# Attention B scored twice: once for the row maxima, once with the keys on partitions

**Profiler page.** One profiled execution on the slowest core, in us unless ns is written; L12 is line 12 of the kernel. 1 busy time (PEld: TensorE's weight loads), 2 busy tenths in 40 slices (PEclk: granted clock), 3 DMA queues, 4 the chain that ended last, 5 costly groups with the idle time before them and its releaser, 6 DMA issues.

```text
span 1114.0 us, 21303 instructions
## 1 busy us (share of the span) xinstructions
PE 1024.6 (92%) x7264; PEld 592.6 (53%) x7264; DVE 857.2 (77%) x1853; ACT 682.2 (61%) x1513; POOL 600.9 (54%) x680
## 2 busy tenths in 40 slices
PE   1688999999999999999999996879878999998998
PEld 1245555555555555555555553445546666665554
DVE  4777887877777877777778886778678999997654
ACT  2166665665666666666656654433678999997231
POOL 3668876886786777677777731446541211121111
PEclk9999999999999999999999999989998999999999
DMA  8065366465554647635735643000000000000002
GB/s 271 31 170 138 74 183 141 101 153 131 130 128 123 170 85 147 174 72 134 185 107 88 165 131 89 1 1 1 1 1 1 1 1 1 1 1 1 1 1 76
DMA packets 180274, 95.05 MB, mean 85 GB/s; under 512 B 168288, under 2 KB 169056, under 8 KB 175584
## 3 DMA queue, kind: packets, MB, share of 16 engines
q1 hardware_dynamic: 170832, 50.85, 21.5%
q10 hardware_dynamic: 9360, 43.01, 11.9%
HBM read 49.64 MB, written 2.26 MB: 47 GB/s over the span
## 4 chain that ended last, share of the span: by engine, by line
PE 66%; issue 14%; DVE 8%; POOL 6%; ACT 4%; DMA 1%; POOLq 1%; SPq 0%; DVEq 0%; ACTq 0%
PE bank L941 15%; PE bank L943 15%; PE bank L942 15%; PE bank L1022 3%; PE bank L1024 3%; PE bank L1023 3%; POOL shift L631 3%; PE bank L1043 3%; PE bank L1045 3%; PE bank L1044 3%; DVE xn L1379 2%; PE bank L1025 1%; PE bank L951 1%; POOL rq L616 1%; PE bank L1133 1%
## 5 line engine op out<-in xcount | busy, mean ns | idle before, releaser
L485 POOL TENSOR_TENSOR rt<-rt 128x512 f32<-128x512 f32 x80 | 100.9, 1265 | 157.5 <-DVE rt L1456 157.5
L1496 DVE SCALAR_TENSOR_TENSOR bw_hi<-bank,rden,bw_hi 128x128 f16<-128x128 f32 (+3 forms) x256 | 123.2, 543 | 60.3 <-ACT bw_hi L719 60.3
L699 ACT ACTIVATE prob<-bank,shift,c_score_b 128x128 f32<-128x128 f32 (+3 forms) x256 | 145.7, 631 | 14.6 <-POOL shift L631 14.0
L688 ACT ACTIVATE bank<-bank,shift,c_score 128x128 f32<-128x128 f32 (+3 forms) x256 | 147.2, 604 | 2.1
L719 ACT ACTIVATE bw_hi<-bank,rden 128x128 f16<-128x128 f32 (+3 forms) x256 | 114.0, 529 | 32.8 <-DVE rden L1489 32.8
L1470 DVE TENSOR_REDUCE smax<-bank 128x1 f32<-128x512 f32 (+3 forms) x256 | 109.1, 481 | 26.2 <-PE bank L1025 24.7
L631 POOL TENSOR_TENSOR shift<-smax,c_score_b 128x1 f32<-128x1 f32 (+1 forms) x192 | 36.6, 191 | 158.4 <-DVE smax L1480 152.2
L1480 DVE TENSOR_REDUCE smax<-bank 128x1 f32<-128x128 f32 (+3 forms) x256 | 108.5, 483 | 13.3 <-PE bank L1244 12.3
L683 ACT ACTIVATE shift<-smax,c_score 128x4 f32<-128x4 f32 x64 | 19.0, 297 | 158.7 <-DVE smax L1470 158.7
L941 PE MATMUL bank<-xt,wq_hi 128*128 128x512 f16 x256 | 98.1, 383 | 3.5 <-DVE rt L1456 2.2
L1274 PE MATMUL bank<-ident,prob 128*128 128x128 f32 x640 | 98.3, 285 | 0.5 <-DVE ptb L1797 0.5
(11 more groups left out here) (218 smaller groups left out, 2846.0 us busy)
## 6 DMA issues: line engine op xcount, KB each, us to landing
qcode<-in_q_codes ACTq DMA_DIRECT2D x8, 1024.0 KB, 5.0
qscale<-scales_q ACTq DMA_DIRECT2D x7, 1024.0 KB, 7.4
ocode<-in_o_codes ACTq DMA_DIRECT2D x7, 1024.0 KB, 4.8
oscale<-scales_o ACTq DMA_DIRECT2D x7, 1024.0 KB, 8.4
kvcode<-in_k_codes ACTq DMA_DIRECT2D x8, 256.0 KB, 7.8
kvcode<-in_v_codes ACTq DMA_DIRECT2D x8, 256.0 KB, 8.2
x<-in_x SPq DMA_DIRECT2D x2, 1024.0 KB, 7.1
out<-x SPq DMA_DIRECT2D x8, 256.0 KB, 2.0
```

Source lines behind the costliest of these rows:

```text
L688: act.activation(a_rows(i, s), a_rows(i, s), ACT.Exp, bias=shift[:, s % 2, c:c + 1], scale=c_score[:, 0:1], accum_out=bank[3][:, SUMS_AT + ...
L699: act.activation(prob[:, i2, S_OFF[i]:S_OFF[i] + w], bank[bk][:, o:o + w], ACT.Exp, bias=shift[:, i2, c:c + 1], scale=score[:, 0:1]).then_ ...
L1496: dve.scalar_tensor_tensor(out=p_row[:, s % 2, LO_AT[i]:LO_AT[i] + P_STEP * i + 1:P_STEP], in0=turned_back(i, s), scalar=rden[:, s % 2, c: ...
```

**Timings so far.**

- time, median of 3 runs: 1115.89 us (1115.05 to 1116.77)
- the profiled execution: 1116.15 us, its span 1114.0 us
- TensorE matmul busy: 1024.6 us (92%)
- VectorE busy: 857.2 us (77%)
- ScalarE busy: 682.2 us (61%)
- GpSimd busy: 600.9 us (54%)
- mean granted TensorE clock: 0.982
- chain that ended last, by engine: PE 66%, issue 14%, DVE 8%, POOL 6%, ACT 4%

**Computes.**

```python
q = (resid @ Wq).reshape(B, T, 32, 16).transpose(0, 2, 1, 3)
k = (resid @ Wk).reshape(B, T, 8, 16).transpose(0, 2, 1, 3)
v = (resid @ Wv).reshape(B, T, 8, 16).transpose(0, 2, 1, 3)
q = q * cos + _rotate_half(q) * sin
k = k * cos + _rotate_half(k) * sin
qg = q.reshape(B, 8, 4, T, 16)
att = jnp.einsum('bhgqd,bhkd->bhgqk', qg, k) / math.sqrt(16)
att = jnp.where(causal, att, -jnp.inf)
probs = jax.nn.softmax(att, axis=-1)
ctx = jnp.einsum('bhgqk,bhkd->bhgqd', probs, v)
out = ctx.reshape(B, 32, T, 16).transpose(0, 2, 1, 3).reshape(B, T, 512) @ Wo
```

**Change tried.** Scores are computed twice. First as before, with queries on partitions, for the maxima only: the two heads of a pair use the lower and the upper 64 partitions, the keys are no longer padded, and VectorE reduces the two banks of a pair in one instruction. GpSimd splits the maxima of a set (four heads of one batch) into three bfloat16 terms, TensorE turns them, and VectorE copies them out. Then the scores come again with keys on partitions; a matmul of a constant selector with the turned maxima subtracts the maxima inside PSUM, a third matmul adds the mask, and ScalarE's exponential, which has no shift any more, writes to the place from which the product with the values reads. Three banks (4, 6, 7) pass between TensorE and ScalarE. The turns of the probabilities, the copies of the turned blocks and the shifts on GpSimd are gone. The maxima run one to two sets ahead of the exponentials; the loops on ScalarE, VectorE and GpSimd are unrolled.

```diff
-            def b_transposes(n, i, i2, first, awaited):
...
-                    mm = pe.transpose(bank[B_PT_BANK[piece]][:, o:o + P],
-                                      prob[:, i2, S_OFF[i] + kt * P:S_OFF[i] + (kt + 1) * P], ident[:])
...
+            def b_scores(q, c, i):
+                j, b = q // 2, q % 2
+                at = STEP_AT[q, c, i]
+                if at >= 2:
+                    pe.wait_ge(bs_read, at - 1)
+                tiles = ((2, P), (0, 0)) if i == 2 else ((i, 0),)
+                for ti, o in tiles:
+                    for f in range(2):
+                        rows = slice(f * P // 2, (f + 1) * P // 2)
+                        pe.matmul(bank[2 * (at % 2) + f][:, o:o + (ti + 1) * P],
+                                  qt_b[rows, 2 * j + c, b * S + ti * P:b * S + (ti + 1) * P],
+                                  kt_b[rows, j, b * S:b * S + (ti + 1) * P], start=True, stop=False)
+                    for f in range(2):
+                        mm = pe.matmul(bank[2 * (at % 2) + f][:, o + ti * P:o + (ti + 1) * P], ident_b[:], mask_b[:],
+                                       start=False, stop=True)
                 mm.then_inc(bs_ps, 1)
+            def b_turn_max(q):
...
+                for i in range(ST):
+                    mm = pe.matmul(bank[2 * (at % 2)][:, i * P:(i + 1) * P], m_stack[:, i], ident_b[:], start=True,
+                                   stop=True)
...
+            def key_scores(q, c, f, kt, out_ap):
+                j, b = q // 2, q % 2
+                rows = slice(f * P // 2, (f + 1) * P // 2)
+                pe.matmul(out_ap, kt_b[rows, j, b * S + kt * P:b * S + (kt + 1) * P],
+                          qt_b[rows, 2 * j + c, b * S + kt * P:(b + 1) * S], start=True, stop=False)
+            def less_max(q, c, f, kt, out_ap):
+                rows = slice(f * P // 2, (f + 1) * P // 2)
+                pe.matmul(out_ap, sel[rows, c * P:(c + 1) * P], m_turned[rows, q % 2, kt * P:S], start=False, stop=False)
+            def future(out_ap):
+                return pe.matmul(out_ap, mask_b[:], ident_b[:], start=False, stop=True)
+            def b_keys(q, step):
+                load = LOADS * q + 2 * step
+                heads = range(2)
+                out_at = [key_bank(load + f) for f in heads]
+                if load >= 2:
+                    pe.wait_ge(bexp, load - 1)
+                if step == 4:
+                    pieces = ((0, 2, 0), (1, 2, 2 * P))
+                else:
+                    c = step // 2
+                    pieces = ((c, 1, 0), (c, 3, 3 * P)) if step % 2 else ((c, 0, 0),)
+                for c, kt, o in pieces:
+                    for f in heads:
+                        key_scores(q, c, f, kt, out_at[f][:, o:o + S - kt * P])
+                    if step == 0:
+                        pe.wait_ge(bs_read, STEP_AT[q, "max", 0] + 1)
+                    for f in heads:
+                        less_max(q, c, f, kt, out_at[f][:, o:o + S - kt * P])
+                    for f in heads:
+                        mm = future(out_at[f][:, o:o + P])
+                        if (c, kt, o) == pieces[-1]:
+                            mm.then_inc(bk_ps, 1)
...
+            for q in range(-1, SETS + 2):
...
+                if here:
+                    b_keys(q, 0)
+                if ahead:
+                    b_scores(q + 1, 1, 3)
+                if here:
+                    b_keys(q, 1)
+                if q >= 2:
+                    b_ctx_turn(q - 2)
+                if ahead:
+                    b_scores(q + 1, 1, 2)
+                    b_scores(q + 1, 1, 1)
+                if here:
+                    b_keys(q, 2)
+                if back:
+                    b_pv(q - 1, 0)
+                if ahead2:
+                    b_scores(q + 2, 0, 3)
+                if here:
+                    b_keys(q, 3)
+                if back:
+                    b_pv(q - 1, 1)
+                if ahead2:
+                    b_scores(q + 2, 0, 2)
+                if back:
+                    b_pv(q - 1, 2)
+                if ahead:
+                    b_turn_max(q + 1)
+                if here:
+                    b_keys(q, 4)
+                if ahead2:
+                    b_scores(q + 2, 0, 1)
+                if back:
+                    b_pv(q - 1, 3)
```

```diff
+            def b_exps(q, which):
+                home = GROUP * (q % 2)
+                for i in which:
+                    act.wait_ge(bk_ps, LOADS * q + i + 1)
+                    ps = key_bank(LOADS * q + i)
+                    if i < 8:
+                        f, part, c = i % 2, i // 2 % 2, i // 4
+                        act.activation(pt[:, home + 2 * c + f, part * S:(part + 1) * S], ps, ACT.Exp,
+                                       scale=c_score_b[:, 0:1]).then_inc(bexp, 1)
...
+            def b_max(q, c, i):
+                at = STEP_AT[q, c, i]
+                two = banks[:, 2 * (at % 2):2 * (at % 2) + 2]
+                dve.wait_ge(bs_ps, at + 1)
...
+                    last = dve.tensor_reduce(smax_b[:, q % 2, c, :, i], two[:, :, 0:(i + 1) * P], AX, ALU.max)
+                last.then_inc(bs_read, 1)
+            def b_max_out(q):
+                at = STEP_AT[q, "max", 0]
+                dve.wait_ge(bs_ps, at + 1)
+                dve.tensor_copy(m_turned[:, q % 2], bank[2 * (at % 2)]).then_inc(bs_read, 1)
```

More of the change, by code:

```diff
@@ L45 @@
 MASKED = -1e30
-S_OFF = [0, P, 3 * P, 6 * P]
 TRI = 10 * P
[L51 to L56, removed]
 P_BLOCKS = 20
@@ L106 @@
 CTX_BANK = 5
-B_PT_BANK = [3, 4, 7]
+SETS = 2 * KV_HEADS
+B_STEPS = [(0, 0, 3), (0, 0, 2), (0, 0, 1)]
+for _q in range(SETS):
+    B_STEPS += [(_q, 1, 3), (_q, 1, 2), (_q, 1, 1)]
+    B_STEPS += [(_q + 1, 0, 3), (_q + 1, 0, 2), (_q, "max", 0), (_q + 1, 0, 1)] if _q + 1 < SETS else [(_q, "max", 0)]
+STEP_AT = {step: i for i, step in enumerate(B_STEPS)}
+KEY_BANKS = (4, 6, 7)
+LOADS = 10
 LOTS = (("lora_a", "gate", "lora_b"), ("b_q", "b_kv", "b_o"))
@@ L164, in sem @@
             return ctx.enter_context(nc.semaphore(name))
-        bank = [ctx.enter_context(nc.psum_tensor(f"bank{i}", [P, 512], F32)) for i in range(8)]
+        banks = ctx.enter_context(nc.psum_tensor("bank", [P, 8, 512], F32))
+        bank = [banks[:, i] for i in range(8)]
         x = sb("x", [P, NT, D], F32)
@@ L212, in build @@
         rden = sb("rden", [P, 2, ST], F32)
-        prob = sb("prob", [P, 2, TRI], F32)
+        smax_b = sb("smax_b", [P, 2, 2, 2, ST], F32)
+        low_b = sb("low_b", [P, 2, 2, 2, ST], F32)
+        m_stack = sb("m_stack", [P, ST, P], BF16)
+        m_turned = sb("m_turned", [P, 2, S], BF16)
+        sel_f = sb("sel_f", [P, 2 * P], F32)
+        sel = sb("sel", [P, 2 * P], BF16)
         a_ctx = ExitStack()
@@ L262, in build @@
         qt_b = sb("qt_b", [P, B_HEADS // 2, TOK], F16)
-        kt_b = sb("kt_b", [P, KV_HEADS, 2, TOK], F16)
+        kt_b = sb("kt_b", [P, KV_HEADS, TOK], F16)
         bv = sb("bv", [P, NT, KV_HEADS * B_VD + P // GROUP - B_VD + 1], F32)
@@ L299, in build, with key_bank @@
         stage.close()
-        ptb = sb("ptb", [P, 5, TRI], F32)
-        xt_32 = xt[:].rearrange("p i k n -> p (i k n)").bitcast(F32)
-        pt_home = [ptb[:, i] for i in range(5)] + [xt_32[:, i * TRI:(i + 1) * TRI] for i in range(3)]
+        pt = sb("pt", [P, 8, TRI], F32)
         ctx_t = sb("ctx_t", [P, S], F32)
         rden_b = sb("rden_b", [P, ST, GROUP], F32)
-        def b_bank(i, s):
-            return (S_LAST[s % 2], 0) if i == 3 else S_BANK[i]
+        def key_bank(load):
+            return bank[KEY_BANKS[load % 3]]
         def a_bank(i, s):
@@ L362, in build @@
         zeros_done, bt_ps, bt_act, bt_dve = (sem(n) for n in ("zeros_done", "bt_ps", "bt_act", "bt_dve"))
-        bs_ps, bsmax, bshift, bexp, brden, bpt_ps, bpt_act, bpt_dve, bctxt_ps, bctxt, bctx_ps, bctx = (sem(n) for n in (
-            "bs_ps", "bsmax", "bshift", "bexp", "brden", "bpt_ps", "bpt_act", "bpt_dve", "bctxt_ps", "bctxt", "bctx_ps",
-            "bctx"))
+        d_sel, bs_ps, bs_read, bsplit, bsplit_done, bk_ps, bexp, brden, bctxt_ps, bctxt, bctx_ps, bctx = (
+            sem(n) for n in ("d_sel", "bs_ps", "bs_read", "bsplit", "bsplit_done", "bk_ps", "bexp", "brden", "bctxt_ps",
+                             "bctxt", "bctx_ps", "bctx"))
         def load_codes(eng, n, j):
@@ L417, in _ @@
             load_codes(sp, "o", 0)
+            sp.dma_start(sel_f[:], t_in["sel"]).then_inc(d_sel, 16)
             def turn_head(j, s, first):
@@ L602, in _ @@
             pool.wait_ge(wlo_done, 3)
-            pool.memset(kt_b[:].rearrange("p h f n -> p (h f n)").bitcast(F32), 0.0).then_inc(zeros_done, 1)
+            pool.memset(m_stack[:].rearrange("p i n -> p (i n)").bitcast(F32), 0.0).then_inc(zeros_done, 1)
+            pool.wait_ge(d_sel, 16)
+            pool.tensor_tensor(sel[:], sel_f[:], one[:].broadcast_to([P, 2 * P]), ALU.mult).then_inc(zeros_done, 1)
```

(164 more changed lines are left out.)

**Effect.** New time over old: 1.0162, so slower.

The kernel became slower: 1134.95 us median of 4 runs (1130.24 to 1135.49) against 1115.47 us, a ratio of 1.0162 (95% interval 1.0142 to 1.0181). The profiled execution is the quickest of the four, 1130.24 us with a span of 1128.1 us and a mean TensorE clock of 0.980; the other three lie within 0.6 us of 1135 at a clock of 0.973 or 0.974. So the two traces differ by 14.1 us of span, the medians by 19.5 us; where the other three lost their 5 us no trace shows.

A forecast was written before the change was run, and what follows sets the result against it. TensorE was taken to bound attention B: 8.6 us plus 1.6 us made 10.2 us a set, 163 us instead of 189 for 16 sets. The 26 us saved, less about 7 us for filling, gave 1097 us (1076 to 1121).

The forecast's parts named there:

- Three engines near full in the kernel before: Steady attention B, 180 us: TensorE busy 174.9, VectorE 167.8, ScalarE 166.3 us; four heads cost 11.8 us.
- The turns of the probabilities: TensorE in attention B: 40 turns of float32 probabilities per set are removed from the path, 5.3 us.
- VectorE and ScalarE stop limiting: Attention B, per set: ScalarE needs 8.6 us or less, VectorE an estimated 7.8 us; neither limits any more.
- The 64-row halves overlap: TensorE's three column streams go as two 64-row halves; if these overlap, each costs 1.1 us a set.
- The way to a slower kernel that the prediction named: 64-row halves run one after another: 3.2 us more, set over 12.5 us, about 1130 us; chance of slower 0.16.
- its own terms (10.2 + 3.2 us): Attention B: 10.2 us forecast per set, plus 3.2 us a set if the 64-row halves do not overlap.
- I put 1.6 us on both: Per set, estimated: halves alternating with full-height masks 16 times, and ScalarE waiting with only three banks between it and TensorE.
- the forecast's 8.6 us for TensorE's other work: TensorE per set after removed and added work, 3.2 us less than before, without the 1.6 us for alternation and waits.
- Filling costs about 7 us: Attention B's start and end: maxima, split and turn precede the first exponential, the last product stands alone; about 7 us back.
- a further cost: End of attention B: the last product with the values stands alone, part of the about 7 us for filling.

**Why the prediction was wrong.**

It forecast 1097 us; 1135 us was measured, where the kernel before took 1115.5 us. Four heads took 13.19 us instead of 11.73, both at a granted clock of 1.00. The main cause is the alternation of the matrix array between 64-row pairs and full-height masks, 16 times there and back in each set of four heads: 0.20 us each, 3.2 us a set. Moving the masks to half height, with the same columns, took the kernel from about 1135 to 1102.8 us (27.1 us between the traces); moving one of the two full-height masks of each of the eight pieces with keys on partitions ahead of the subtraction, so that the height changes there twice as often with the same matmuls, took it to 1158.0 us.

- Three engines near full in the kernel before, 11.8 us for four heads: right, 11.73 us.
- The turns of the probabilities (5.3 us a set) go, VectorE and ScalarE stop limiting: right by busy time. VectorE fell from 857.2 to 795.0 us busy, ScalarE from 682.2 to 616.1 us, and in a window of steady state each is busy about 11 of 20 us, TensorE 18.8.
- The 64-row halves overlap: right. Two matmuls of 512 columns take 0.23 us, as long as one of full height. The way to a slower kernel that the prediction named, halves running one after another, is not what happened; that its 1130 us came close to the time is luck, and its own terms (10.2 + 3.2 us) would have made 13.4 us a set and not 12.5.
- "I put 1.6 us on both", the alternation of halves and masks and the waits on three banks: this is the step that failed. No row gave the price of a change of height; it was guessed. Together they came to over 4 us a set: 3.2 us for the alternation, and 1.0 us of listed waits. The waits were not mainly the ones named: 0.82 us of them are for the division of the context, whose place in VectorE's order the prediction did not look at, and 0.18 us for the exponentials. With the forecast's 8.6 us for TensorE's other work a set comes to 8.6 + 3.2 + 1.0 = 12.8 of the 13.19 us that it took; the rest is not attributed. The forecast was 10.2 us a set, and before it was 11.73 us.
- With the half-height masks and the earlier division together a set takes 10.39 us and the kernel 1087.35 us. That is near the 10.2 us, but not by the forecast's terms: most of the alternation and the wait for the division are gone, and the set still lies 1.8 us above the 8.6 us. About 0.9 us of that are listed waits for ScalarE, the kind of wait that the prediction named; the products with the values and the turn of the context still change the height, and the rest is open. With only the division moved the kernel took 1121.08 us, still slower than before.
- Filling costs about 7 us: wrong. What the stage takes beyond 16 sets fell from 18.3 to 15.8 us. The beginning did get longer, by 10.4 us up to the first turn of the context, but the end got shorter, where the prediction expected a further cost: the last three turns take 25.5 us instead of 32.4.
- Missed: the clearing of the padded keys on GpSimd, 6.99 us, stood ahead of work that the stage needs. In the trace without it attention B starts 6.8 us earlier, which hid a third of the 20.9 us that the stage itself got longer. No run put the clearing back.

**What to carry to other kernels.**

Packing two short contractions into the halves of the array saves columns, and what stands between them at another height takes some of it back: count the changes of height in TensorE's order and charge each about 0.1 us, here as much as two masks of 128 columns. In this kernel three streams of columns (two of scores, one of subtractions) at half price save about 3.3 us a set, an estimate from 0.22 us for 512 columns, and the changes cost 3.2 us. A small full-height matmul such as a mask can be split into two half-height ones over the same rows; a pair of heads then takes 0.12 us for its masks, about as much as the columns of two full-height ones (0.05 us each). And when an engine gets less work, look at the order of what is left on it: a division that stood behind a reduction and had to free a PSUM bank kept TensorE waiting 0.82 us a set, in 14 of 16 sets, while VectorE had time to spare.

**What the hardware showed beside.**

- A change between 64-row and full-height matmuls costs about 0.09 us one way and 0.11 us the other at the full clock, the same for pieces of 128 to 512 columns; it stands in no duration of a single matmul, only in the distances between starts. Two masks take 0.22 us also where the product with the values follows, which uses 128 rows and 32 columns of the array.
- Dropping the per-partition shift made a 512-wide exponential 120 ns shorter (803 to 683 ns). The Trainium skill, ScalarE: Activation LUTs, What ACT_TABLE_LOAD costs, gives about 93 ns for a per-partition operand; here it is 120 ns, and the measurement decides.
- While TensorE waits for the last queries and keys of the stage, its granted clock falls: the mean is 0.64 from 820 to 840 us and 0.85 in the next 20 us, where the kernel before had 0.77 and 0.97; it stands at 0.50 from 826 to 846 us, before from 831 to 841 us. Before it fell, TensorE had stood idle twice for over 1 us, in both kernels. At the lower level (1.2 GHz) a pair of masks lasts 0.39 us instead of 0.28, and a piece of 512 columns with keys on partitions takes 1.30 us from start to start instead of 0.76. In the kernel after TensorE works at that level from 837.6 to about 846 us almost without a gap, which by these two figures costs some 3 us, an estimate; no run isolated it.
- GpSimd stands still for some 7 us ahead of its first tensor operation after the reduction over partitions (7.50 us before, 7.07 us after), for no reason that the trace names. The transfer that its operation after the change awaits had landed long before: it was issued at 19.4 us and took 12.4 us.
